# Transposing six of eight normalized token tiles by DMA instead of on the matmul engine, in a transformer layer

### What is the reference?

```
x = x + attn(layernorm(x)) @ Wo + bo            # 32 dims x 64 per head group, softmax over 4096 tokens
W = (wq - 128) * scale[:, None]                 # for gate, up (5632 x 2048) and down (2048 x 5632)
n = layernorm(x)                                # the second normalization
x = x + (silu(n @ Wgate.T) * (n @ Wup.T)) @ Wdown.T
```

### What was edited?

Tiles 0 to 5 are turned by transposing transfers (`dma_start_transpose`, `ln2st` straight to `ln2xT`), issued by the sync engine behind the loads of the first gate and up chunk. Their six turns on the matmul engine and the twelve copies go. Tiles 6 and 7 are turned on the matmul engine as before. The buffer, the first feed-forward matmuls and the second chunk's load wait on the transfers' semaphores `d_l2` in place of the turns' counts.

```diff
+    d_l2 = [sem("d_l2_0"), sem("d_l2_1")]
 # sync engine
             if hc == 1:
-                e.wait_ge(p_l2, 16)
+                e.wait_ge(p_l2, 4)
+                e.wait_ge(d_l2[0], 48)
+                e.wait_ge(d_l2[1], 48)
                 e.wait_ge(v_bo, 8)
...
             if hc == 0:
+                for qt in range(6):
+                    e.wait_ge(b_ln, qt + 1)
+                    e.dma_start_transpose(out=ln2x3[:, :, qt * 128:(qt + 1) * 128],
+                                          in_=ln2st[qt % 2][:, :]).then_inc(d_l2[qt % 2], 16)
                 e.wait_ge(p_o, 32)
 # vector engine; the scalar engine's copy alike
-            if qt >= 1:
-                keep2(qt - 1)
+        keep2(6)
         keep2(7)
 # scalar engine
             if qt >= 2:
-                e.wait_ge(p_l2, 2 * (qt - 1))
+                e.wait_ge(d_l2[s], 16 * (qt // 2))
             e.activation(out=ln2st[s][:, :], in_=res[:, qt * D:(qt + 1) * D], func=AF.Identity,
                          bias=negmr[s][:, :], scale=rstd[s][:, :]).then_inc(b_ln, 1)
 # matmul engine
         def turn2(qt):
             e.wait_ge(b_ln, qt + 1)
-            if qt >= 1:
-                e.wait_ge(v_l2, qt)
-                e.wait_ge(b_l2, qt)
-            else:
-                e.wait_ge(v_o, 6)
+            if qt == 7:
+                e.wait_ge(v_l2, 1)
+                e.wait_ge(b_l2, 1)
...
-                if (qt, fob) == (3, 2):
-                    turn2(1)
                 for fi in range(16):
                     t = project(qt, fob, fi, OBANK[qt][fob])
                 t.then_inc(p_o, 1)
-            turn2(0 if qt == 2 else qt - 1)
+        turn2(6)
...
         e.wait_ge(v_o, 31)
-        e.wait_ge(v_l2, 4)
-        e.wait_ge(b_l2, 4)
+        for s in range(2):
+            e.wait_ge(d_l2[s], 32)
         e.wait_ge(a_gw, 1)
         gate(0, 0)
         e.wait_ge(a_uw, 1)
         up(0, 0)
         turn2(7)
         e.wait_ge(v_o, 32)
-        e.wait_ge(v_l2, 8)
-        e.wait_ge(b_l2, 8)
+        for s in range(2):
+            e.wait_ge(d_l2[s], 48)
+        e.wait_ge(v_l2, 2)
+        e.wait_ge(b_l2, 2)
         gate(0, 1).then_inc(p_g, 1)
```

More of the change, by code:

```diff
@@ L747, in keep2 @@
         def keep2(qt):
-            e.wait_ge(p_l2, 2 * qt + 1)
+            e.wait_ge(p_l2, 2 * (qt - 6) + 1)
             e.tensor_copy(out=ln2x3[:, 0:8, qt * 128:(qt + 1) * 128],
@@ L913, in keep2 @@
         def keep2(qt):
-            e.wait_ge(p_l2, 2 * qt + 2)
+            e.wait_ge(p_l2, 2 * (qt - 6) + 2)
             e.copy(out=ln2x3[:, 8:16, qt * 128:(qt + 1) * 128],
```

### What does the profiler show before the change?

How to read it: one execution, slowest core, us unless ns; L and a number is a source line. 1 busy time by engine, 2 the same in 40 slices (tenths; PEclk the granted TensorE clock), 3 DMA queues, 4 the chain that set the end, 5 groups by cost and what they waited for, 6 DMA issues and landing times.

```text
span 2838.3 us, 48333 instructions; the slowest of 8 cores (2828.2 to 2838.3 us)
## 1 busy us (share of the span) xinstructions
PE 2763.7 (97%) x18402; PEld 1161.1 (41%) x18402; DVE 1069.4 (38%) x1322; ACT 1467.6 (52%) x1354; POOL 269.8 (10%) x381
## 2 busy tenths in 40 slices
PE   5989999999999999999999998999999999999999
PEld 3533333333333333333333333344444444444443
DVE  6822343343443433433433432562232323222233
ACT  5977666666666666666666666434223031321301
POOL 3320211111111111111111110000000000000000
PEclk9999999999999999999999999999999999999999
DMA  9901222222222222112112115608547172654714
GB/s 276 248 14 32 40 35 40 40 35 44 36 37 45 33 42 40 20 25 40 20 26 40 21 24 121 234 1 260 155 130 226 45 225 86 201 155 128 228 46 178
DMA packets 147674, 260.61 MB, mean 92 GB/s; under 512 B 73902, under 2 KB 81660, under 8 KB 134908
## 3 DMA queue, kind: packets, MB, share of 16 engines
q1 hardware_dynamic: 137788, 221.80, 27.2%
q0 software_dynamic: 9664, 35.73, 8.0%
HBM read 261.95 MB, written 20.71 MB: 100 GB/s over the span
## 4 chain that ended last, share of the span: by engine, by line
PE 93%; ACT 2%; DMA 2%; issue 2%; DVE 0%; SPq 0%; POOL 0%; ACTq 0%; POOLq 0%; DVEq 0%
PE PSA L999 34%; PE PSA L1221 11%; PE PSA L1172 11%; PE PSA L1179 11%; PE PSA L1050 10%; PE PSA L1075 8%; PE PSA L1081 4%; PE PSA L1122 3%; DMA xst<-xb 1%; ACT pt L894 1%; ACT lnst L867 1%; DMA featsT<-featd 0%; PE PSA L973 0%; PE PSA L1019 0%; ACT lnxT L872 0%
## 5 line engine op out<-in xcount | busy, mean ns | idle before, releaser
L894 ACT ACTIVATE pt<-PSA,biasB 128x1024 bf16<-128x1024 f32 x1024 | 1083.5, 1111 | 546.3 <-PE PSA L1050 486.0
L999 PE MATMUL PSA<-lnxT,wb 128*128 128x512 bf16 x4352 | 1005.8, 381 | 4.0 <-DVE kqm L626 3.2
L999 PEld LDWEIGHTS PSA<-lnxT,wb 128*128 128x128 bf16 x4352 | 399.8, 98 | 550.1 <-issue 122.7
L1050 PE MATMUL PSA<-qq,kk 64*128 64x512 bf16 x2048 | 322.6, 383 | 19.3 <-ACT pt L894 15.9
L1075 PE MATMUL PSA<-pt,vv 128*32 128x512 bf16 x4096 | 314.1, 383 | 5.6 <-DMA vv<-vts 5.1
L1172 PE MATMUL PSA<-ln2xT,wgb 128*128 128x512 bf16 x1408 | 311.2, 379 | 3.0 <-ACT wgb L903 1.7
L1179 PE MATMUL PSA<-ln2xT,wub 128*128 128x512 bf16 x1408 | 311.2, 379 | 0.0
L953 ACT ACTIVATE gsil<-PSA,sgc 128x1024 bf16<-128x1024 f32 x44 | 49.0, 1114 | 487.6 <-PE PSA L1172 487.6
L610 DVE TENSOR_SCALAR kk<-PSA,bks 64x512 bf16<-64x512 f32 x226 | 168.0, 743 | 279.1 <-PE PSA L999 275.1
L803 DVE SCALAR_TENSOR_TENSOR gub<-PSA,suc,gsil 128x1024 bf16<-128x1024 f32 x44 | 56.5, 1284 | 446.9 <-PE PSA L1179 446.9
L617 DVE TENSOR_SCALAR vts<-PSA,bvs 128x512 bf16<-128x512 f32 x120 | 90.0, 750 | 347.6 <-PE PSA L999 347.6
(11 more groups left out here) (107 smaller groups left out, 1529.7 us busy)
## 6 DMA issues: line engine op xcount, KB each, us to landing
wdi<-wd SPq DMA_DIRECT2D x44, 1024.0 KB, 6.2
xst<-xb SPq DMA_DIRECT2D x32, 1024.0 KB, 12.1
wb<-wq POOLq DMA_DIRECT2D x16, 512.0 KB, 6.8
wob<-wo POOLq DMA_DIRECT2D x16, 512.0 KB, 7.3
owbf<-wob SPq DMA_DIRECT2D x4, 2048.0 KB, 21.9
out<-res SPq DMA_DIRECT2D x8, 1024.0 KB, 4.0
wb<-wk POOLq DMA_DIRECT2D x15, 512.0 KB, 7.4
wb<-wv POOLq DMA_DIRECT2D x15, 512.0 KB, 6.2
```

What stands on the lines that cost most here:

```text
L894: e.activation(out=pt[b % 4][:, qh * TO:(qh + 1) * TO], in_=bkf(2 * qh, 2), func=AF.Exp, bias=biasB[w % 2][:, x // 16:x // 16 + 1], scale= ...
L999: m = e.matmul(ps.rearrange("p (i t) -> p i t", t=128), wt[:, fi * 128:(fi + 1) * 128], lnx4[:, i, :, fi, :], start=(fi == 0), stop=(fi == ...
L1050: t = e.matmul(bkf(2 * qh + th), kk[w % 2][r:r + 64, c:c + 128], qq[w % 2][h][r:r + 64, qh * 512:(qh + 1) * 512], start=True, stop=True)
```

### What were the times without the change?

| | |
|---|---|
| profiled execution | 2841.02 us, span 2838.3 us on its slowest core |
| matmul engine busy | 2763.7 us, 97% of the span |
| vector / scalar engine busy | 1069.4 us (38%) / 1467.6 us (52%) |
| share of the chain that ended last | PE 93%, ACT 2%, DMA 2%, issue 2% |
| output projection and turns in the chain | about 1812 to 1916 us |
| granted clock of the matmul engine there | 1.00 in every 10 us from 1800 to 1950 us |

### What was predicted before the run?

The matmul engine was taken as the bound around the change, running projection and turns back to back. Six turns of 0.89 us come off: 2839.1 - 5.3 = 2833.8 us, predicted as 2834 us, range 2828 to 2842 us.

### Did it help?

Run time stayed within half a per cent, down by 0.2%.

The changed kernel takes 2833.76 us (median of 15 runs) against 2837.59 us of the kernel before, timed on the same chip. The ratio is 0.998, with a 95% interval of 0.9972 to 0.9989: of 2837.6 us that is 5.7 us less, between 3.1 and 7.9. Some executions (six of the 15 of the changed kernel, one of the 15 before) are disturbed, with the cores of one die at a lower granted clock: the two medians hold them, all ratios here leave them out, and where a profile fell into one, a core of the other die is read.

A forecast was written before the change was run, and what follows sets the result against it.

The forecast's parts named there:

- six turns at their length in the chain of waits: Between output projection matmuls: six turns of 0.89 us leave the matmul engine, shortening the chain by 5.3 us.
- the copies: On vector and scalar engines: six copies each are removed, which were off the path; no gain counted for them.
- no new wait: Normalized tiles about 15 us apart: buffers are read out in time, first four tiles land long before the first gate matmul.
- the hand-over to the second chunk: After the last turn: the 7.35 us load still waits for the same turn and merely comes 5.3 us earlier.
- the feed-forward stage: After the turned tiles: the stage keeps its length and only starts earlier.
- the wide transfer: Six 128x2048 transposing transfers added: each about 4.8 us on the queue and 6 to 10 us to landing.
- The strongest way to a slower time: Transfers at about 25 us a tile: first gate matmuls and second chunk's load stand some 70 us, about 2905 us; slower-by-over-2% chance 0.05.

### Why was the prediction right?

The main cause: in the output projection the matmul engine sets the end, and the change takes six turns of 0.89 us off it. The stretch from the first projection matmul to the first gate matmul (the first that reads the turned tiles) fell from 103.92 us to 98.55 us, by 5.37 us, and the time from 2837.59 to 2833.76 us (ratio 0.998, interval 0.9972 to 0.9989). With the six turns alone put back, while the transfers still did the work, the stretch was 103.92 us again and the ratio 0.9998; with each of them made four times, 24 turns, it was 120.00 us and the ratio 1.0054.

- The forecast took six turns at their length in the chain of waits, 6 x 0.89 = 5.3 us, and not at the length of their rows: the transposes overlap, so 16 of them, at 219 ns each in the trace, hold the chain for 0.89 us, 56 ns each. That was the right price: 24 of them made the stretch 21.45 us longer.
- It gave the copies no worth, since vector and scalar engine were off the path. With copies put back in the six places on both engines and the turns left out, the stretch was 98.55 us and the ratio 0.998.
- It said that no new wait would come. None did: 386 projection matmuls stand in one piece of 83.31 us in the chain. With each tile transferred twice the stretch was 98.56 us.
- It said that the hand-over to the second chunk would only move, and that the feed-forward stage would keep its length. The last turn (0.91 us) and the load of the second gate chunk behind it (7.54 us, 7.35 before) follow as before, and from the first gate matmul to the end the mean of the eight cores is 922.8 us against 922.6 us.
- It sized the wide transfer, by four times the columns, at 4.8 us on the queue and 6 to 10 us to landing. This term was too large: the 128x2048 transfers took 1.87 us and 4.3 us, the 128x512 ones 1.19 us and 2.5 us. It did not matter here, since 12.5 us or more pass before a buffer is written again, and the last of the six transfers had landed more than 18 us before the first gate matmul.
- The strongest way to a slower time, a transfer of about 25 us a tile, did not happen: 4.3 us to landing, at most 5.3 us with twice as many of them.

That the forecast of 2834 us and the measured 2833.76 us agree so closely is luck. The forecast took its 5.3 us off 2839.07 us, a median of three executions, where 15 of them gave 2837.59 us; and its range of 2828 to 2842 us also holds the time of the kernel before. What bears it out is the difference: 5.3 us forecast, 5.37 us measured in the stretch, and 5.7 us, between 3.1 and 7.9, by the ratio of the times.

The granted clock of the matmul engine was 1.00 in every 10 us of this stretch before and after, so no part of the gain is from the clock.

The Trainium skill, "VectorE: DVE Perf Modes", section "The three transpose paths", gives 390 ns for a 128x128 bf16 transpose on TensorE and 1309 ns by DMA, and its section "Rules for kernel authors" advises TensorE if PSUM will do as the destination. The trace agrees with the order: the 16 blocks of a tile took 0.89 us of the chain on the matmul engine, and 4.3 us by transfer. It does not agree with the sizes: 16 times the page's figure would be 6.2 us on TensorE, an estimate, and the blocks turned back to back took 0.89 us. By the page's advice the tiles would have stayed on the matmul engine; here the slower path was the better one for six of them, since the matmul engine had no idle time in this stretch and each transfer had landed well before its buffer or its result was wanted. The same skill, "TensorE: Matmul & The Clock Gate", section "Part 4: PE-mode transpose", says that such a transpose ends in PSUM and wants a copy behind it; the copies of about 0.7 us and 1.0 us on vector and scalar engine before the change agree, and putting copies back cost the stretch nothing.

### What carries over to other kernels?

Where one engine runs without a gap, work that it does in passing is worth exactly its length in the chain of waits, and a path that takes nearly five times as long (4.3 us against 0.89 us a tile) for the same work is a gain if it lands before its result is wanted and before its source is written again. Count only what leaves the bound engine: here 0.89 us a tile, and nothing for the copies on the others. For a change of 0.2% the length of one stage between two fixed instructions tells causes apart that the times alone barely tell: here it agreed within 0.01 us between cores with complete records, while the spans of the cores differed by 7 to 10 us.

### What did the runs show of the hardware that was not expected?

The time of a transposing transfer between SBUF tiles grew far less than its size: four times the columns (128x2048 against 128x512) took 1.87 us instead of 1.19 us on the queue and 4.3 us instead of 2.5 us to landing. That is (4.3 - 2.5) / 3 = 0.6 us for each further 512 columns, an estimate from two sizes that stand in different stages of the kernel. With a second transfer of the same size right behind each, the median landing of all twelve was only 4.8 us.

Transposes on the matmul engine cost far less among matmuls than the length of their rows: 16 in a row held the chain for 0.89 us and 64 for 3.57 us, 56 ns each at a granted clock of 1.00, where the trace gives 219 ns as the length of each.
